# A four-layer GNN on one core: edge records of one word, edge lists over 128 partitions, the first table stored from ScalarE's queue, and the src scatters moved

**Profile.** One profiled execution on the slowest core, in us unless ns is written; L12 is line 12 of the kernel. 1 busy time (PEld: TensorE's weight loads), 2 busy tenths in 40 slices (PEclk: granted clock), 3 DMA queues, 4 the chain that ended last, 5 costly groups with the idle time before them and its releaser, 6 DMA issues.

```text
span 24200.6 us, 271191 instructions
## 1 busy us (share of the span) xinstructions
PE 10265.5 (42%) x49576; PEld 8494.0 (35%) x49576; DVE 12182.8 (50%) x40176; ACT 3806.1 (16%) x10510; POOL 14588.4 (60%) x14798
## 2 busy tenths in 40 slices
PE   0000000677662777774444454445444644464441
PEld 0000000566662555553133343334333433333331
DVE  0088860566664888887333343334333533353335
ACT  0000000445552444443200010001000100030000
POOL 0037887455555777775277747774777477607773
PEclk9999999755655777776555565556555655585555
DMA  9900000111120111111122232223222222222222
GB/s 15 2 1 3 2 12 3 42 39 40 40 39 17 37 35 35 35 35 25 56 54 54 54 73 54 54 54 73 54 54 53 74 54 53 49 82 56 53 53 36
DMA packets 1512822, 998.96 MB, mean 41 GB/s; under 512 B 1205205, under 2 KB 1259005, under 8 KB 1512093
## 3 DMA queue, kind: packets, MB, share of 16 engines
q0 software_dynamic: 473088, 772.58, 13.9%
q1 hardware_dynamic: 1035914, 214.92, 10.8%
q10 hardware_dynamic: 3218, 6.40, 0.1%
HBM read 805.14 MB, written 181.91 MB: 41 GB/s over the span
## 4 chain that ended last, share of the span: by engine, by line
PE 23%; issue 19%; DVE 19%; POOL 14%; DMA 14%; another core or an unknown queue 5%; DVEq 4%; ACT 1%; POOLq 0%; SPq 0%; ACTq 0%
PE PS L696 11%; DMA G<-tab,REC 10%; POOL G L534 8%; POOL rec_dst L512 5%; PE PS L654 3%; DVE ACC L1351 3%; PE PS L664 2%; PE PS L615 2%; DVE NEW L1286 2%; DVE TMAX L1254 2%; DVE ACC L1229 2%; POOL rec_src L512 2%; DVEq L1167 1%; DVE STG L1159 1%
## 5 line engine op out<-in xcount | busy, mean ns | idle before, releaser
L534 POOL DMA_INDIRECT G<-tab,REC x8320 | 7882.5, 947 | 4331.7 <-issue 3193.4
L1351 DVE TENSOR_TENSOR ACC<-ACC,PS 128x128 f32 (+1 forms) x8320 | 2394.7, 288 | 6670.8 <-PE PS L696 4614.1
L696 PE MATMUL PS<-STG,G 128*128 128x128 f32 x13312 | 3426.3, 439 | 5033.7 <-DMA G<-tab,REC 2493.5
L696 PEld LDWEIGHTS PS<-STG,G 128*128 128x128 f32 x13312 | 2964.5, 328 | 5498.3 <-issue 3099.6
L534 POOL DMA_INDIRECT HT<-tab,REC x3328 | 3193.8, 960 | 2270.1 <-PE PS L664 1080.6
L512 POOL DMA_INDIRECT rec_dst<-STGS x1568 | 1909.5, 1218 | 2059.6 <-DMA STGS<-HT 1605.9
L512 POOL DMA_INDIRECT rec_src<-STG x1568 | 1598.1, 1019 | 653.1 <-issue 469.8
L654 PE MATMUL PS<-EDM,node_tmp 128*128 128x2 f32 (+1 forms) x6656 | 1186.1, 303 | 1678.6 <-DVE FAC L1312 1537.4
L654 PEld LDWEIGHTS PS<-EDM,node_tmp 128*128 128x128 f32 x6656 | 1112.7, 253 | 1859.8 <-DVE FAC L1312 1700.8
L1159 DVE TENSOR_TENSOR STG<-iota,REC 128x512 f32<-128x512 f32 x2080 | 1428.3, 687 | 150.1 <-issue 149.0
L664 PE MATMUL PS<-HT,STG 128*128 128x129 f32 (+1 forms) x6656 | 1425.7, 381 | 8.1 <-DVE HT L1185 8.1
(11 more groups left out here) (203 smaller groups left out, 16957.2 us busy)
## 6 DMA issues: line engine op xcount, KB each, us to landing
G<-tab,REC POOLq DMA_INDIRECT x8320, 2.5
tab<-STG SPq DMA_DIRECT2D x392, 256.0 KB, 2.0
HT<-tab,REC POOLq DMA_INDIRECT x3328
tab<-STG SPq DMA_DIRECT2D x98, 512.0 KB, 2.6
REC<-rec_dst SPq DMA_DIRECT2D x2496, 6.0 KB
rec_dst<-STGS POOLq DMA_INDIRECT x1568
rec_src<-STG POOLq DMA_INDIRECT x1568
REC<-rec_src SPq DMA_DIRECT2D x416, 4.0 KB
```

What stands on the lines that cost most here:

```text
L534: pool.indirect_dma_start(dest[:, q * GRP + j, 0:table.shape[1]], None, table, bass.IndirectOffsetOnAxis(REC[:, q, j, word:word + 1], 0)). ...
L696: last = mm(PS[q % 2][:, j * P:(j + 1) * P], rows[:, 0:D], hot, start=True, stop=True)
L1351: last = v.tensor_tensor(a, a, s, ALU.add)
```

**Starting point.**

- median of 3 runs: 24290.51 us (24286.13 to 24330.12)
- span of the profiled execution: 24200.6 us
- PE busy: 10265.5 us (42%)
- DVE busy: 12182.8 us (50%)
- ACT busy: 3806.1 us (16%)
- POOL busy: 14588.4 us (60%)
- DMA packets: 1512822, of these under 512 B 1205205
- queue of SyncE (q1): 1035914 packets, 214.92 MB

**Computes.**

```python
edge_index = jnp.stack([src, dst])
x = _layernorm(x + _L0_gnn_ref(x, edge_index, ...))            # attention, 1 head, over dst
x = _layernorm(x + _L1_gnn_ref(x, edge_index, ...))            # attention, 4 heads, over dst, with self loops
x = _layernorm(x + _L2_gnn_ref(x, edge_index, edge_attr_4, ...))
x = _layernorm(x + _L3_gnn_ref(x, edge_index, edge_type_8, ...))

# L0: h = x @ W; raw = leaky_relu(e_src[src] + e_dst[dst]); softmax over the edges of each dst
#     agg = segment_sum(h[src] * alpha, dst)
# L2, four steps: h = gru(segment_sum((h @ W_edge + b_edge)[argmax(edge_feat), src], dst), h)
# L3: agg = segment_sum(inv_deg[src] * (x @ W)[edge_type, dst], src)
```

**Modification.**

- A record is now one 4-byte word: the index (source node times 4 plus edge type for `rec_dst`; dst node times 8 plus edge type for `rec_src`) shifted left by 8 bits, with the node within the block in the low 8 bits (255 where no edge is). The fill of the empty places is one contiguous DMA for each record array.
- After the last scatter of an array the whole array is loaded once, VectorE unpacks it (`unpack`), and two index arrays (`idx_att`, `idx_l2`; later `idx_l3`) are stored to DRAM. The node words stay in `LOC` in SBUF, so the groups' loads fetch only 4 bytes a record, and no longer wait for the one-hot rows.
- The edge lists lie over 128 partitions with 1562 edges each and 64 edges left over (before: 127 partitions of 1563 and one with the rest). The words of the records are made within `rank(0)`, after the counting.
- Table 0 is stored from ScalarE's queue, so SyncE's order no longer puts it behind the stagings.
- The 28 steps of `rec_src` between the `rec_dst` scatters and layer 0 are gone from there: 14 more run between layers 0 and 1 (50 instead of 36), and 14 more in layer 1's node phase (42 instead of 28, three in each iteration).

```diff
-SC_A, SC_B, SC_L1 = SCK, 36, NI
-SC_C = SCI - SC_A - SC_B - SC_L1
+SC_B, SC_L1 = 50, NI
+SC_C = SCI - SC_B - SC_L1
...
-        rec_dst = dram("rec_dst", [P * T + P * C, 3], I32)
-        rec_src = dram("rec_src", [P * T + P * C, 2], I32)
+        rec_dst = dram("rec_dst", [P * T + P * C, 1], I32)
+        rec_src = dram("rec_src", [P * T + P * C, 1], I32)
+        idx_att = dram("idx_att", [P, T], I32)
+        idx_l2 = dram("idx_l2", [P, T], I32)
+        idx_l3 = dram("idx_l3", [P, T], I32)
...
-        rec1 = HT[:, 0:4 * C].bitcast(I32).rearrange("p (c f) -> p c f", f=4)
-        rec2 = HT[:, 5 * C:8 * C].bitcast(I32).rearrange("p (c f) -> p c f", f=3)
+        rec1 = HT[:, 0:2 * C].bitcast(I32).rearrange("p (c f) -> p c f", f=2)
+        rec2 = HT[:, 6 * C:8 * C].bitcast(I32).rearrange("p (c f) -> p c f", f=2)
...
-        emp = xf[:, 2 * T + 4 * C:2 * T + 4 * C + 3 * MW].bitcast(I32).rearrange("p (c f) -> p c f", f=3)
-        small = xf[:, 2 * T + 4 * C + 3 * MW:]
+        emp = accf[:, 3 * C:3 * C + 2 * T].bitcast(I32).rearrange("p (k c) -> p k c", k=2)
...
-            for vec, tile in ((dst, dst_i), (src, src_i), (edge_type_8, typ_i)):
-                sp.dma_start(tile[0:P - 1, 0:ECOL], vec[0:full].rearrange("(p c) -> p c", p=P - 1)).then_inc(s_ints, 16)
-                sp.dma_start(tile[P - 1:P, 0:ELAST], vec[full:E].rearrange("(p c) -> p c", p=1)).then_inc(s_ints, 16)
-            sp.dma_start(attr[0:P - 1, 0:ECOL, :],
-                         edge_attr_4[0:full, :].rearrange("(p c) f -> p c f", p=P - 1)).then_inc(s_ints, 16)
-            sp.dma_start(attr[P - 1:P, 0:ELAST, :],
-                         edge_attr_4[full:E, :].rearrange("(p c) f -> p c f", p=1)).then_inc(s_ints, 16)
-
-            def prefill(recs, words, ready):
-
-                sp.wait_ge(s_emp0, ready)
-                view = recs[0:P * T, :].rearrange("(p t) f -> p t f", p=P)
-                for k in range(4):
-                    sp.dma_start(view[:, k * MW:(k + 1) * MW, :], emp[:, :, words]).then_inc(s_empty, 16)
-
-            prefill(rec_dst, slice(0, 3), 1)
-            prefill(rec_src, slice(1, 3), 2)
+            def load_edges(vec, tile, done):
+
+                sp.dma_start(tile[:, 0:ECOL], vec[0:full].rearrange("(p c) -> p c", p=P)).then_inc(done, 16)
+                sp.dma_start(tile[0:ETAIL, ECOL:ECOL + 1],
+                             vec[full:E].rearrange("(p c) -> p c", c=1)).then_inc(done, 16)
+
+            load_edges(dst, dst_i, s_dsts)
+            sp.dma_start(attr[:, 0:ECOL, :],
+                         edge_attr_4[0:full, :].rearrange("(p c) f -> p c f", p=P)).then_inc(s_ints, 16)
+            sp.dma_start(attr[0:ETAIL, ECOL:ECOL + 1, :],
+                         edge_attr_4[full:E, :].rearrange("(p c) f -> p c f", c=1)).then_inc(s_ints, 16)
+            load_edges(src, src_i, s_ints)
+            load_edges(edge_type_8, typ_i, s_ints)
+
+            sp.wait_ge(s_emp0, 1)
+            for k, recs in enumerate((rec_dst, rec_src)):
+                sp.dma_start(recs[0:P * T, :].rearrange("(p t) f -> p (t f)", p=P), emp[:, k, :]).then_inc(s_empty, 16)
...
-            sp.wait_ge(s_pos, ECH + 1)
-            stage_steps(1, 0, SC_A)
...
-            def load_group(n, i, q, ring, base, view, width, recs_ready, gathered):
+            def load_group(n, i, q, ring, base, view, recs_ready, gathered):
                 wait(sp, gathered[q], (base * (NG // ring) + i) * (16 * GRP))
-                sp.sem_inc(s_turn, 1)
-                wait(sp, s_hot, i * ring + (n * NG + (q + 1 - ring)))
-                sp.dma_start(REC[:, q, :, 3 - width:3],
-                             view[:, bass.ds(i * (ring * GRP) + q * GRP, GRP), :]).then_inc(recs_ready[q], 16)
-
-            def load_records(n, recs, width):
-
-                view = recs[0:P * T, :].rearrange("(p t) f -> p t f", p=P)
+                sp.dma_start(REC[:, q, :], view[:, bass.ds(i * (ring * GRP) + q * GRP, GRP)]).then_inc(recs_ready[q], 16)
+
+            def unpack_records(key, packed, recs, indices):
+
+                for s in range(2):
+                    sp.wait_ge(s_scat[s], (key + 1) * (SCI * SCOL * 16))
+                sp.dma_start(packed, recs[0:P * T, :].rearrange("(p t) f -> p (t f)", p=P)).then_inc(s_packed, 16)
+                for k, (to, tile) in enumerate(indices):
+                    sp.wait_ge(s_idx, 2 * key + k + 1)
+                    sp.dma_start(to, tile).then_inc(s_idxo, 16)
...
-            store_table(0, tab0, 1)
-
-            for s in range(2):
-                sp.wait_ge(s_scat[s], (SCI + SC_A) * SCOL * 16)
+            unpack_records(0, W_d, rec_dst, ((idx_att, IDX_d), (idx_l2, W_d)))
+
+            sp.wait_ge(s_idxo, 2 * 16)
             load_records_attention(0)
             sp.wait_ge(s_pos, ECH + 1)
-            stage_steps(1, SC_A, SC_B)
+            stage_steps(1, 0, SC_B)
...
-                        stage_columns(1, s, i * (SC_C // NPI) + k, SC_A + SC_B + SC_L1)
+                        stage_columns(1, s, i * (SC_C // NPI) + k, SC_B + SC_L1)
...
+            unpack_records(1, W_s, rec_src, ((idx_l3, W_s),))
             store_table(6, tab3, NREL)
-            for s in range(2):
-                sp.wait_ge(s_scat[s], 2 * SCI * SCOL * 16)
-            load_records(6, rec_src, 2)
+            sp.wait_ge(s_idxo, 3 * 16)
+            load_records(6, idx_l3)
...
+                    pool.indirect_dma_start(recs, bass.IndirectOffsetOnAxis(STGS[:, s, c, 0:1], 0),
+                                            STGS[:, s, c, 1:2], None).then_inc(s_scat[s], 16)
...
-            scatter_steps(1, 0, SC_A)
...
-            scatter_steps(1, SC_A, SC_B)
+            scatter_steps(1, 0, SC_B)
             gather_attention(1, tab1, scattering=True)
-            scatter_steps(1, SC_A + SC_B + SC_L1, SC_C)
+            scatter_steps(1, SC_B + SC_L1, SC_C)
...
+            def store_block(i, q):
+
+                act.wait_ge(s_ev, i * 2 + (q + 1))
+                act.dma_start(tab0[bass.ds((i * 2 + q) * P, P), :], STG[:, q, 0:D + 1]).then_inc(s_tab[q], 16)
...
+                        if store and not (isinstance(i, int) and i * 2 + q == 0):
+                            store_block(*off(i, q, 2, -1))
                 steps(act, TBI, body, peel=(n == 0))
+                if store:
+                    store_block(TBI - 1, 1)
+                    for q in range(2):
+                        act.wait_ge(s_tab[q], 16 * TBI)
+                        act.sem_inc(s_turn, 1)
+                    act.sem_inc(s_tb_all, 1)
...
-                    act.wait_ge(s_rec_a[q], (i + (n * NIA + 1)) * 16)
-                    act.sem_inc(s_turn, 1)
                     for j in range(GRP):
                         ch.done(act.activation(DIST[:, j * P:(j + 1) * P], iota[:, :], ACT.Square, scale=-1.0,
-                                               bias=REC[:, q, j, 2:3].bitcast(F32)))
+                                               bias=LOC[:, bass.ds(i * (AR * GRP) + (q * GRP + j), 1)]))
...
+            turn_blocks(0, 0, store=True)
...
+            def make_records():
+
+                dve.wait_ge(s_ints, 6 * 16)
+
+                top, et, w = tmp_b, tmp_a, tmp_b.bitcast(I32)
+                ch.done(v.tensor_reduce(top, attr, AX.X, ALU.max))
+                ch.wait()
...
+                for recs, node, times, kind, at in ((rec1, src_i, NET, et, dst_i), (rec2, dst_i, NREL, typ_i, src_i)):
+
+                    ch.done(v.scalar_tensor_tensor(w, node, float(times), kind, ALU.mult, ALU.add))
+                    ch.wait()
+                    ch.done(v.tensor_scalar(w, w, LBITS, None, ALU.logical_shift_left))
+                    ch.done(v.tensor_scalar(eq.bitcast(I32), at, P - 1, None, ALU.bitwise_and))
+                    ch.wait()
+                    ch.done(v.tensor_tensor(recs[:, :, 1], w, eq.bitcast(I32), ALU.bitwise_or))
...
+                if key == 0:
+                    make_records()
...
-            dve.wait_ge(s_empty, 8 * 16)
-            rank(0, dst_i, rec1, 3)
-            rank(1, src_i, rec2, 2)
+            dve.wait_ge(s_dsts, 2 * 16)
+            dve.wait_ge(s_empty, 2 * 16)
+            rank(0, dst_i, rec1)
+            rank(1, src_i, rec2)
+
+            def unpack(key, packed, plain, by_four=None):
+
+                dve.wait_ge(s_packed, (key + 1) * 16)
+                ch.done(v.tensor_scalar(plain, packed, (1 << LBITS) - 1, None, ALU.bitwise_and))
+                ch.wait()
+                ch.done(v.tensor_copy(LOC[:, :], plain))
+                ch.wait()
+                dve.sem_inc(s_loc, 1)
+                if by_four is not None:
+                    ch.done(v.tensor_scalar(by_four, packed, LBITS + 2, None, ALU.logical_shift_right))
+                    ch.wait()
+                    dve.sem_inc(s_idx, 1)
+                ch.done(v.tensor_scalar(packed, packed, LBITS, None, ALU.logical_shift_right))
+                ch.wait()
+                dve.sem_inc(s_idx, 1)
...
```

(139 more changed lines are left out.)

11 lines of the change are left out of this document (removed).

**Estimate beforehand.** Until layer 0 the fill of the empty records, then GpSimd's scatters, set the end. Up to layer 0 -1,458 us, given back +143, +60 and +15: net -1,240, so 23,050 us, range 22,860 to 23,240.

**After the run.** New time over old: 0.9432, so faster.

The kernel after takes 22921.72 us (median of 4 runs, 22918.34 to 22929.75) against 24302.53 us of before on the same chip: ratio 0.9432, 95% interval 0.9419 to 0.9445, or -1381 us. The spans of the two profiled executions differ by 1281 us only (24200.6 and 22919.3): the profiled execution of before was some 100 us shorter than the timed ones. The first experiment bears on that.

The account below looks back on a forecast made before the run.

Parts of the forecast that it names:

- The start of the scatters: Opening: loads and fill end near 60 us instead of 1172, record words add about 35, scatters start some 1,075 us earlier.
- The 60 us: Opening: the time near which loads and fill would end, with one contiguous fill and lists over all partitions.
- From the last scatter to layer 0: Before layer 0: 286 us of src scatters leave, table 0 hides under dst scatters (-142), unpacking adds about 45.
- What is given back: After layer 0: 112 more scatters between layers 0 and 1 cost +143 us; layer 1's node phase about +60.
- The node phase of layer 1: 24 instead of 16 scatters in each of 14 iterations of some 30 us make it scatter-bound: about +60 us.
- "No change" in the layers' own loops: Gather passes of the layers: they issue the same gathers, so no change was expected there.
- The danger that VectorE crowds GpSimd: Layers 2 and 3: each of their 8320 gathers loses 0.36 us, +2,990, time 26,040; slower had chance 0.03.
- Unpacking before layer 3: Before layer 3: unpacking the records was to cost +15 us.

Follow-up runs that it names:

- The first experiment: The kernel before, unchanged, run for one more profile: time 24388.14 us, span 24386.4 us.

**Why the prediction was right, and where its terms were mis-sized.**

**The main cause.** The kernel before began with about a millisecond in which VectorE waited for one thing, the fill of the empty `rec_src` records. The fill read two of every three words of a buffer, so each record went out as a packet of 8 bytes: some 205,000 packets in 912 us, at 2 GB/s. Filling the same two-word records from a contiguous buffer, with nothing else changed, took the kernel from 24362.07 us to 23298.33 (-1064). That is most of the -1381 us that the whole change measured. A word per record was one way to make the fill contiguous; it was not needed for it.

**The second cause.** With the edge lists put back over 127 partitions, the changed kernel took 23114 us instead of 22922 (+192). Loads ran at 27 GB/s there, and at 367 to 404 over 128 partitions. With both layout edits and nothing packed, the old kernel took 23101 us, 197 less than with the contiguous fill alone.

**The start of the scatters: right in kind, too small for the timed runs.** The forecast was that loads and fill end near 60 us instead of 1172, that making the record words costs 35 us behind that, and that the scatters start 1,075 us earlier. In the two profiles they start 1108.6 us earlier (1562.7 to 454.1): loads and fill end at 35 us, and from there to the first scatter it is 419 us instead of 391, +28. The scatters' own stretch stayed, as forecast (2409.0 us against 2410.7). The 60 us had no row behind them.

**The total.** The forecast of 23,050 lies 128 us above the measured 22,922. Between the two profiles it misses by 41 us only (1281 against 1,240 forecast), and there misses of opposite sign partly cancel: start, way to layer 0 and node phase came out 34, 16 and 39 us better than forecast, while layers 0 and 1, forecast as unchanged, took some 36 and 16 us more. Most of the rest is the 100 us by which the timed runs of before exceeded its profile. The forecast took the size of the fill's wait from that one profiled execution, in which it was 911 us. In a second profile of the unchanged kernel, from another job, it was 1057.9, in an execution 185.8 us longer. A longer fill in the timed runs is therefore the likely reason; they have no trace that shows it.

**From the last scatter to layer 0: right.** Forecast: 286 us of src scatters leave, 142 us of table 0 are hidden, 45 us for unpacking come on, so -383. Measured: 417.7 to 18.7 us, -399; the unpacking with its load and stores takes less than 19 us instead of 45, a figure that had no row behind it. With the 224 scatters put back in front, layer 0 started 277 us later; with the table's store put back on SyncE's queue, 128 us later. The building of the table fits beside the scatters: these took 957 ns each as before.

**What is given back: right between the layers, too large in the node phase.** 112 more scatters between layers 0 and 1 were put at +143 us; from the end of layer 0's node phase to the first store of table 1 it was 147.4 us and is 287.4, +140. The node phase of layer 1 was put at +60. Its 14 loads of the nodes' own rows of the table spread over 421.1 us instead of 400.5, +21. The mechanism was right, as it did become scatter-bound: 332 scatters at 1043 ns and 318 ns of gap make 32.7 us for 24, the pace of its iterations (421.1 / 13 = 32.4). But the sum was not: the forecast's own figures, 24 scatters at 1.38 us against iterations of 30 us, give 14 x 3.1 = 44 us and not 60, and the iterations had taken 400.5 / 13 = 30.8 us before.

**"No change" in the layers' own loops: nearly.** The danger that VectorE crowds GpSimd did not come: a gather of layers 2 and 3 takes 948 ns against 947. Unpacking before layer 3, put at +15 us, cost nothing that shows: GpSimd's longest wait there, for the first records of layer 3, is 656 to 660 us in four executions with wide records and 655 to 658 in four with packed ones. From layer 2's first gather to the end there are 12187 us instead of 12173, which looks like the 15 us, but two executions of the kernel before differ by 38 in that stretch. Layer 0 became slower. From its first gather to the start of table 1 it takes 3101, 3100 and 3121 us in three kernels with wide records, and 3157, 3149, 3166 and 3147 in four with packed ones: some 45 us that the forecast did not have. The cause is open. ScalarE's operation that reads the node words from `LOC` instead of `REC` is hardly longer (389 ns against 387); which of the changes in that loop costs the time (the column of `LOC` is computed, the record loads no longer wait) was not tried.

**What packing is worth.** The old kernel with both layouts right takes 23101 us, the packed one 22922. Of these 180 us, the moved scatters account for 93 to 128 (time and span with them put back) and table 0's store for about 104. Together, if the two add, that is more than 180. A second comparison, within one job, says the same: the packed kernel with only table 0's store put back on SyncE's queue took 23026 us, 76 less than the old one with both layouts, and it still had the moved scatters, worth 93 or more. So packing to one word gained nothing by itself that these runs can show, and probably cost a little, in layer 0. No run packs the records and changes nothing else.

**What to carry to other kernels.**

When an engine stands idle behind a DMA, look at the packets and bytes of that stretch before thinking about the amount of data: 1.7 MB held VectorE for 911 us because each packet had 8 bytes, and a contiguous source buffer of its own cured it. Split a load over all 128 partitions and put the remainder in a small second DMA: over 127 partitions the same lists cost 192 us more. Moving work from a stretch where only its engine runs pays only as far as the new place is not such a stretch too: of the 277 us that the moved scatters saved before layer 0, 140 came back between layers 0 and 1. The windows of both places show it beforehand. And take the size of a wait from more than one execution before forecasting its removal.

**What was not expected of the hardware.**

- The wait for the fill by 8-byte packets is not of a fixed size: 911.4 us in one execution and 1057.9 in another of the same program, in another job, while the wait for the loads ahead of it differed by 0.4 us. The runs of the kernel before had medians from 24189 to 24362 us in three jobs. Without that fill the opening is steady: in three profiles of kernels that share the changed opening the first scatter came at 454.1, 454.5 and 454.8 us.
- A record of one word is scattered no faster than one of three: GpSimd is busy 957 ns for 128 records in both, and the whole stretch takes 2409.0 us against 2410.7.
